# Value, projection and last down products with the high-half matmuls first and the low-half ones last

**Trace summary.** How to read it: one execution, slowest core, us unless ns; L and a number is a source line. 1 busy time by engine, 2 the same in 40 slices (tenths; PEclk the granted TensorE clock), 3 DMA queues, 4 the chain that set the end, 5 groups by cost and what they waited for, 6 DMA issues and landing times.

```text
span 1400.4 us, 20362 instructions
## 1 busy us (share of the span) xinstructions
PE 1351.3 (96%) x6832; PEld 1115.5 (80%) x6832; DVE 820.8 (59%) x1525; ACT 605.7 (43%) x1745; POOL 447.8 (32%) x379
## 2 busy tenths in 40 slices
PE   7879999999999999999989999999999999999988
PEld 6666788888888888888877888888888888888766
DVE  4475876868686877687775434343434343434656
ACT  6451343434343434334354545354545454545420
POOL 4542343424353434344333312121212122221210
PEclk9989999999999999999999999999999999999999
DMA  6110010202010101011110201010101010111001
GB/s 216 23 46 24 23 54 8 60 15 60 15 52 22 52 22 45 30 37 37 38 38 0 61 16 60 15 60 15 52 22 52 22 52 22 45 30 46 23 1 60
DMA packets 30417, 55.15 MB, mean 39 GB/s; under 512 B 3504, under 2 KB 3760, under 8 KB 30384
## 3 DMA queue, kind: packets, MB, share of 16 engines
q1 hardware_dynamic: 30096, 54.20, 12.5%
q10 hardware_dynamic: 288, 0.52, 0.2%
HBM read 52.62 MB, written 2.10 MB: 39 GB/s over the span
## 4 chain that ended last, share of the span: by engine, by line
PE 76%; DVE 16%; issue 5%; ACT 2%; POOL 1%; DMA 0%; SPq 0%; DVEq 0%; ACTq 0%; POOLq 0%
PE ps L202 22%; PE ps L206 21%; PE ps L205 21%; PE ps L585 7%; PE ps L566 4%; DVE m L760 3%; DVE wol L197 2%; DVE OTl L789 1%; ACT prob L697 1%; DVE m L756 1%; DVE x L301 1%; DVE stats L264 1%; DVE x L795 1%; DVE nmax L807 1%; DVE xTl L241 1%
## 5 line engine op out<-in xcount | busy, mean ns | idle before, releaser
L885 POOL TENSOR_TENSOR prob<-prob,rsum 128x512 f32<-128x512 f32 x128 | 133.3, 1041 | 564.6 <-DVE rsum L813 564.6
L202 PE MATMUL ps<-xTh,wtl 128*128 128x512 f32 x680 | 280.1, 412 | 2.6 <-DVE xTl L241 1.6
L206 PE MATMUL ps<-xTh,wth 128*128 128x512 f32 x680 | 268.1, 394 | 0.0
L205 PE MATMUL ps<-xTl,wth 128*128 128x512 f32 x680 | 267.1, 393 | 0.0
L795 DVE TENSOR_TENSOR x<-ps,x 128x512 f32<-128x512 f32 x128 | 88.2, 689 | 270.3 <-PE ps L206 269.4
L202 PE MATMUL ps<-woh,OTl 128*128 128x512 f32 x528 | 211.5, 400 | 8.4 <-DVE OTl L789 7.9
L206 PE MATMUL ps<-woh,OTh 128*128 128x512 f32 x528 | 208.8, 395 | 0.0
L205 PE MATMUL ps<-wol,OTh 128*128 128x512 f32 x528 | 208.8, 395 | 0.0
L741 ACT ACTIVATE OTh<-ps 128x512 fp32r<-128x512 f32 x128 | 76.2, 595 | 274.0 <-PE ps L206 273.9
L185 POOL TENSOR_TENSOR wtl<-raw,wth 128x512 fp32r<-128x512 f32 x108 | 143.5, 1330 | 73.4 <-ACT wth L179 73.4
L206 PEld LDWEIGHTS ps<-xTh,wth 128*128 128x128 f32 x680 | 127.4, 187 | 30.2 <-issue 0.8
(11 more groups left out here) (174 smaller groups left out, 2149.5 us busy)
## 6 DMA issues: line engine op xcount, KB each, us to landing
raw<-in_w_tile SPq DMA_DIRECT2D x108, 256.0 KB, 2.7
raw<-in_w_out SPq DMA_DIRECT2D x72, 256.0 KB, 2.6
qT<-in_ctx SPq DMA_DIRECT2D x8, 256.0 KB, 5.9
x<-in_x SPq DMA_DIRECT2D x8, 256.0 KB, 6.0
out<-x SPq DMA_DIRECT2D x8, 256.0 KB, 2.5
row<-in_rows ACTq DMA_DIRECT2D x2, 256.0 KB, 4.0
cst<-in_consts SPq DMA_DIRECT2D x1, 300.0 KB, 4.5
row<-in_rows SPq DMA_DIRECT2D x1, 256.0 KB, 5.4
```

The source lines that it names most:

```text
L202: mm = pe.matmul(o, wl, xh, start=first, stop=False)
L205: pe.matmul(o, wh, xl, start=False, stop=False)
L206: return pe.matmul(o, wh, xh, start=False, stop=last)
L885: pool.tensor_tensor(four(prob[:, n, :]), four(prob[:, n, :]), rsum[:, n, :].unsqueeze(2).to_broadcast([P, 4, P]), ALU.mult).then_inc(sf.p ...
```

**Starting point.**

| | before |
|---|---|
| time, median of 3 runs | 1402.11 us (1397.73 to 1403.56) |
| span of the profiled execution | 1400.4 us |
| TensorE matmul busy | 1351.3 us, 96% |
| TensorE weight load busy | 1115.5 us, 80% |
| VectorE busy | 820.8 us, 59% |
| ScalarE busy | 605.7 us, 43% |
| GpSimd busy | 447.8 us, 32% |

**Computes.**

```python
def _L1_attn_ref(x, wq, wk, wv, wo):      # 32 heads, 8 key/value heads of 128
    ...                                   # q, k with rotary embedding, causal mask
    att = jax.nn.softmax(scores, axis=-1)
    out = jnp.einsum('bhts,bhsd->bhtd', att, v)
    return out.transpose(0, 2, 1, 3).reshape(B, T, H * HD) @ wo

def _L1_xattn_ref(query, kv, Wq, bq, Wkv, bkv, Wo, bo):
    ...                                   # same head counts, no mask
    o = jnp.einsum('bkglm,bmkd->blkgd', attn, v).reshape(B, L, NHEAD * HDIM)
    return o @ Wo + bo

def _L1_ffn_ref(inputs, gate_w, lora_A, lora_B):
    ...                                   # top 2 of 8 experts, rank 64
    for e in range(N_EXPERTS):
        y = x @ lora_A[e].T @ lora_B[e].T
        out = out + w_full[:, e:e + 1] * y

x = _layernorm(x + _L1_attn_ref(x, ...), axis=-1)
x = _layernorm(x + _L1_xattn_ref(x, ctx_4096, ...), axis=-1)
x = _layernorm(x + _L1_ffn_ref(x, ...), axis=-1)
```

**Modification.** Two helpers issue a list of three-matmul products in two passes: first, for every term, the two matmuls that use the high half of the late operand, then, for every term, the one that uses its low half. `values`, `project` and `e_down` use them: they wait for the high half ahead of the first pass and for the low half between the passes. `values` also waits for the low half of the value tile at the first sequence that uses it.

```diff
--- before.py
+++ after.py
@@ -205,6 +205,20 @@
             pe.matmul(o, wh, xl, start=False, stop=False)
             return pe.matmul(o, wh, xh, start=False, stop=last)
 
+        def product_high_first(pe, o, terms, late):
+
+            for k, (wh, wl, xh, xl) in enumerate(terms):
+                pe.matmul(o, wh, xh, start=(k == 0), stop=False)
+                pe.matmul(o, *((wh, xl) if late == "stationary" else (wl, xh)), start=False, stop=False)
+            return terms
+
+        def product_low_last(pe, o, terms, late):
+
+            for k, (wh, wl, xh, xl) in enumerate(terms):
+                mm = pe.matmul(o, *((wl, xh) if late == "stationary" else (wh, xl)), start=False,
+                               stop=(k == len(terms) - 1))
+            return mm
+
         def wt_tile(w, c, t):
             return w[:, t * D + c * P:t * D + (c + 1) * P]
 
@@ -590,19 +604,24 @@
 
             def values(b):
                 n = V1_USE if b == HB else use(b)
+                terms = [(Vh[:, b, :], Vl[:, b, :], PTh[:, :], PTl[:, :])]
+                pe.wait_ge(g.t_hi, i * NU + n + 1)
+                if b % HB == 0:
+                    pe.wait_ge(g.t_lo, i * NU + (V1_USE if b else 0) + 1)
+                product_high_first(pe, pO, terms, "moving")
                 pe.wait_ge(g.t_lo, i * NU + n + 1)
-                mm3(pe, pO, Vh[:, b, :], Vl[:, b, :], PTh[:, :], PTl[:, :], True, True).then_inc(g.o, 1)
+                product_low_last(pe, pO, terms, "moving").then_inc(g.o, 1)
 
             def project(b):
                 if b == 0:
                     pe.wait_ge(o_lo, i * NO + (g.slot + 1) * NO)
+                pe.wait_ge(g.o_hi, i * B + b + 1)
+                pe.wait_ge(g.y_added, i * B + b + 1)
+                terms = [(OTh[:, h * P:(h + 1) * P], OTl[:, h * P:(h + 1) * P],
+                          woh[:, h * D:(h + 1) * D], wol[:, h * D:(h + 1) * D]) for h in range(REP)]
+                product_high_first(pe, pY, terms, "stationary")
                 pe.wait_ge(g.o_lo, i * B + b + 1)
-                pe.wait_ge(g.y_added, i * B + b + 1)
-                for h in range(REP):
-                    c = slice(h * P, (h + 1) * P)
-                    w = slice(h * D, (h + 1) * D)
-                    mm = mm3(pe, pY, OTh[:, c], OTl[:, c], woh[:, w], wol[:, w], h == 0, h == REP - 1)
-                mm.then_inc(g.y, 1)
+                product_low_last(pe, pY, terms, "stationary").then_inc(g.y, 1)
 
             pe.wait_ge(xt_lo, TURNS[g.k] + B)
             scores(0)
@@ -1149,14 +1168,15 @@
                 t.then_inc(e_turned, 1)
 
             def e_down(b):
-                pe.wait_ge(e_lo, b + 1)
+                pe.wait_ge(e_hi, b + 1)
                 if b >= 2:
                     pe.wait_ge(added, ADDS[5] + b - 1)
                 th, tl = halves_of(down_bufs, b % 2)
-                for c in range(NC):
-                    cc, w = slice(c * P, (c + 1) * P), slice(c * D, (c + 1) * D)
-                    mm = mm3(pe, ps[:, 6 + b % 2, :], th[:, cc], tl[:, cc], woh[:, w], wol[:, w], c == 0, c == NC - 1)
-                mm.then_inc(e_y, 1)
+                terms = [(th[:, c * P:(c + 1) * P], tl[:, c * P:(c + 1) * P],
+                          woh[:, c * D:(c + 1) * D], wol[:, c * D:(c + 1) * D]) for c in range(NC)]
+                product_high_first(pe, ps[:, 6 + b % 2, :], terms, "stationary")
+                pe.wait_ge(e_lo, b + 1)
+                product_low_last(pe, ps[:, 6 + b % 2, :], terms, "stationary").then_inc(e_y, 1)
 
             e_gates_turn(pe, 0)
             e_hidden(pe, 0)
```

**After the run.** Run time stayed within half a per cent, down by 0.48%.

The changed kernel takes 1394.19 us (median of 8 runs, 1392.98 to 1396.55), beside 1401.84 us for the kernel before (8 runs, 1397.73 to 1403.56). The ratio is 0.9952, with a 95% interval from 0.994 to 0.9963: 6.7 us faster, between 5.2 and 8.4 us.

A forecast was written before the change was run, and what follows sets the result against it. TensorE was taken to bound the kernel, busy 96% of 1400.4 us. Removed waits of 7.9 us plus 1.3 us of slow starts gave 9.2 us at most; two thirds, 6 us, were counted, predicting 1396 us, between 1389 and 1404.

The forecast's parts named there:

- TensorE bounds the kernel where the change acts: Whole kernel: TensorE is busy 1351.3 of 1400.4 us, 96%, so only time it stands still for a low half can go.
- The 13 waits for the attention output's low half: Ahead of the projections: 13 waits, 7.9 us, at most 1.3 us each, all go; with slow starts 9.2 us, 6 counted.
- The values gain nothing: Values products: only the weight load waited for the probabilities' low half, 15 times, 4.5 us, no matmul, so no gain.
- The projection that starts at 230.32 us: A projection's first matmul, taken as one of 13 matmul waits: high half there by 228.14 us, low half begun at 229.57.
- The slow start behind a wait: First to second matmul after a wait: 0.34 us instead of 0.23, so some 0.1 us more per wait, 1.3 us in all.
- The other side: Middle wait in 256 products breaks load and matmul overlap: 256 x 0.11 = 28 us, ending at 1424; slower by over 0.5%: 0.09.
- The last down products give nothing: Last down products of the experts: they showed no wait for their low half, so no gain.

**Why the time came out near the forecast, on other terms.**

The kernel became 6.7 us faster (ratio 0.9952, 0.994 to 0.9963; 1394.19 us where 1396 had been forecast, in a range of 1389 to 1404). **The main cause: at a few places where nothing else was late behind the wait, TensorE no longer waits for VectorE to finish a low half. With the new order given to 24 of the 264 products alone and the other 240 as before, the kernel took 1393.88 us, 0.9952 of the kernel before, the ratio of the whole change.** The intervals of the two ratios, some 1.6 us to either side, leave room for a small difference between the two; the traces show one more product that pays, the projection of the third sequence in the last cross attention group (some 0.35 us), and seven of the 24 that give next to nothing (0.08 us in all). Point by point:

- *TensorE bounds the kernel where the change acts, and only its standing still can be won.* Right. With the new order kept but both halves waited for ahead of the first matmul, the ratio was 1.0002 (0.9994 to 1.0011). The order itself is worth nothing.
- *The 13 waits for the attention output's low half that the profile lists for the matmuls, 7.9 us and 1.3 us of slow starts behind them, go, and two thirds, 6 us, reach the end; what is lost are waits at the ends of stages, where VectorE is behind anyway.* They did go, but this step sized them wrongly: only the two longest, 1.3 us each, reached the end, and these are the ones that do stand at the end of a stage. They stand at the projection of the seventh sequence in the last group of each attention, behind two rounds of transposes and with no tile of a next group to fill the time; changed alone, these two products gave 2.5 us (0.9982, 0.997 to 0.9993). The other eleven, 5.3 us, stood unchanged in the kernel of the 24 products and cost it no more than some 0.1 us. In each of the first seven self attention groups the half microsecond won at the second sequence's projection came back as a wait for the next sequence's probabilities: in the changed kernel 12 waits of 6.4 us, seven of them these, stand where the kernel before had one of 0.8 us. VectorE and what hangs on it set that time, whether TensorE came 0.46 us earlier to the projection or not.
- *The values gain nothing, since no matmul row shows a wait for their low half.* This step failed. Changed alone, the values products gave 0.9981 (0.9972 to 0.9991), 2.7 us. Each of the first seven cross attention groups got 0.23 us shorter, at the first sequence's values, where the weight load had waited 0.38 us for the low half; the eighth got 0.13 us there. In self attention they gave nothing. Why is not shown; in the kernel before VectorE is busier there (60.57 of the 80 us from 165 us on, beside 180.01 of the 425 us from 905 us on, in cross attention), which would fit.
- *The projection that starts at 230.32 us, quoted as one of the 13 waits.* It is none of them. It is the last projection of the first group, and the matmul row lists no idle time ahead of it, only the weight load's does, 0.49 us. Yet it is one that pays: 0.22 us of late start and 0.1 us of slow start. Seven such projections, one at the end of each self attention group that another follows, gave 2.4 us, and with only the last projection of each group changed the ratio was 0.9977 (0.9967 to 0.9988).
- *The slow start behind a wait, some 0.1 us, goes with it.* Right for the short waits that paid, of which it was a third to a half. At the two longest and at the second sequence's projection it stayed almost whole: the step from the first matmul to the second was 0.34 us and is 0.31 us.
- *The other side: a wait in the middle of a product breaks the overlap of weight load and matmul, 28 us.* It did not happen. Across the new wait the matmuls keep their step of 0.23 us, at most 0.24 us at all 264 products of the changed kernel's trace. The low half was there in time at every one, so what a late one would cost there is not shown.
- *The last down products give nothing.* They were not tried alone. In the trace the changed kernel's lead over the kernel before stays the same over the whole stage that holds them, to 0.02 us.

So the time came out near by luck, by two errors that cancelled: the listed waits were worth 2.5 us and not 6, and some 4 us came from waits that the profile's list for the matmul row does not hold, at the last projections of the self attention groups and the first values of the cross attention groups for the most part. A matmul record here is 0.39 us long while the next starts 0.23 us after it, so a loss of up to 0.16 us a gap is covered by the record, and the list says less than the gap for longer ones. The Trainium skill, Perfetto Trace Analysis, section "Identifying the Most-Contended Engine", warns that matmul busy time is no good measure of how near a kernel is to the engine's limit, since pipelined instructions look smaller in the trace. In this profile's records the matmuls look longer than their step, 0.39 beside 0.23 us; the warning holds, the sign is the other.

The parts measured apart add up to more than the whole (2.7, 3.2 and 3.9 us for the values, the last and the other projections, beside 6.7 us). Each of these has an interval some 2.8 us wide; the traces, stretch by stretch, agree to some hundredths where the groups repeat, and there the parts and the whole fit.

**What to carry to other kernels.**

Look for lost time by the step from start to start of the engine that bounds, and in its weight loads' waits, not in the idle time of overlapping records alone. Before counting a wait as a gain, follow the engine to its next wait: what the second one hangs on decides whether the first pays, and a wait pays where the work behind it is ready, here at the end of a group, at a cross attention group's first values, or where nothing fills the time. Waiting for a late operand only ahead of the matmuls that need it cost nothing here, even where it won nothing.

**What the runs showed of the hardware.**

The granted clock of TensorE differed between runs of the same code. Just ahead of the first scores, where both programs are the same, the profile by stretches (length, then busy us of PE, PEld, DVE, ACT and POOL with their counts, granted clock, DMA share, GB/s) shows for the kernel before:

```profile
134.00:138.00 4.00, 2.91 (x14) 1.62 (x14) 4.00 (x9) 2.41 (x5) 0.00 (x0) 1.00 0.00 0
138.00:141.40 3.40, 3.22 (x8) 2.57 (x9) 1.71 (x6) 0.00 (x0) 1.54 (x2) 0.50 0.00 0
```

and for the changed kernel, over the same stretch:

```profile
134.00:138.00 4.00, 3.28 (x17) 1.83 (x15) 4.00 (x9) 2.50 (x5) 0.00 (x0) 1.00 0.00 0
138.00:141.40 3.40, 2.85 (x13) 2.39 (x14) 2.08 (x6) 0.28 (x1) 1.17 (x2) 1.00 0.00 0
```

TensorE had been busy for 2.91 and 3.28 of the 4 us ahead; one run fell to the lower level of 1.2 GHz for 3.4 us, in which 8 matmuls started, and the other stayed at 2.4 GHz. The way to the first scores took 154.37 and 152.78 us, and 149.39 us in a kernel with the new order and both halves waited for ahead, all with the same program up to there.

The same happened once more behind the last cross group, where TensorE waits 4.2 us in both kernels before the experts go on. The lower level began at the end of that wait (1342.9 of 1342.99 us) in the kernel before, and within it (1332.9 of 1334.85 us) in the changed one. First the kernel before, then the changed one:

```profile
1342.90:1346.30 3.40, 3.31 (x10) 2.82 (x11) 3.06 (x7) 0.60 (x1) 0.00 (x0) 0.50 0.01 2
```

```profile
1332.90:1339.70 6.80, 4.85 (x14) 3.98 (x15) 4.81 (x8) 0.60 (x1) 1.05 (x1) 0.50 0.00 1
```

The lead of the changed kernel since the first scores of that group was 1.74 us ahead of this stretch and 1.03 us behind it, so the longer one took back 0.7 us. A difference of 1 or 2 us between two single traces can be this; the repeated groups, at full clock, are where such a change is to be read.
